# Four attention layers on a graph: chunked prologue, counts for layer 2 from layer 0, and a repeat loop in units of 128 rows

**Profile.** How to read it: one execution, slowest core, us unless ns; L and a number is a source line. 1 busy time by engine, 2 the same in 40 slices (tenths; PEclk the granted TensorE clock), 3 DMA queues, 4 the chain that set the end, 5 groups by cost and what they waited for, 6 DMA issues and landing times.

```text
span 4324.1 us, 96787 instructions
## 1 busy us (share of the span) xinstructions
PE 4138.4 (96%) x42322; PEld 4106.4 (95%) x42322; DVE 3730.6 (86%) x8069; ACT 1056.1 (24%) x1637; POOL 6.5 (0%) x31
## 2 busy tenths in 40 slices
PE   4899999999989999999979999999996799999999
PEld 4899999999989999999979999999995799999999
DVE  5788878888889999999978888888887899999998
ACT  4566666666401111111111101101101100000000
POOL 0000000000000000000000000000000000000000
PEclk6899999999989999999989999999998899999999
DMA  6788888888400000000010000000000000000000
GB/s 190 225 264 259 258 264 259 265 257 263 151 11 16 13 16 16 11 16 16 11 50 14 11 16 14 11 16 14 11 11 8 11 15 15 16 16 16 12 15 13
DMA packets 367268, 333.48 MB, mean 77 GB/s; under 512 B 12800, under 2 KB 359168, under 8 KB 366848
## 3 DMA queue, kind: packets, MB, share of 16 engines
q1 hardware_dynamic: 366848, 327.34, 24.2%
HBM read 305.93 MB, written 21.36 MB: 76 GB/s over the span
## 4 chain that ended last, share of the span: by engine, by line
PE 94%; issue 4%; ACT 2%; DVE 1%; POOL 0%; ACTq 0%; POOLq 0%; DVEq 0%
PE acc L862 86%; PE acc L869 2%; PE ps_pack L814 2%; PE ps_wh L789 2%; PE ps_wh L781 1%; ACT e L942 1%; ACT hT L948 0%; DVE t L525 0%; PE ps_bc L838 0%; ACT wh L954 0%; ACT diag L995 0%; ACT xnew L1020 0%; POOL packer L414 0%; DVE xnew L677 0%; DVE q L632 0%
## 5 line engine op out<-in xcount | busy, mean ns | idle before, releaser
L862 PE MATMUL acc<-vals,q 128*128 128x129 f32 x33280 | 3881.8, 277 | 34.0 <-DVE q L632 34.0
L862 PEld LDWEIGHTS acc<-vals,q 128*128 128x128 f32 x33280 | 3779.2, 192 | 44.7 <-DVE q L632 28.4
L632 DVE SCALAR_TENSOR_TENSOR q<-rrow,R,mask 128x512 f32<-128x512 f32 x4160 | 2969.1, 748 | 306.6 <-PE acc L862 97.8
L965 ACT ACTIVATE adj_bf<-adj_int,threshold 128x1024 bf16<-128x1024 int32 x480 | 546.2, 1147 | 262.0 <-PE ps_pack L814 252.4
L604 DVE TENSOR_SCALAR mask<-bits 128x512 uint16<-128x512 uint16 (+1 forms) x2080 | 442.7, 288 | 19.1 <-ACT taurow L1002 10.4
L1020 ACT ACTIVATE xnew<-acc,rec 128x128 f32<-128x128 f32 x192 | 54.5, 366 | 893.3 <-DVE rec L658 893.3
L814 PEld LDWEIGHTS ps_pack<-packer,adj_bf 128*128 128x128 bf16 x4096 | 176.7, 97 | 10.3 <-issue 3.4
L814 PE MATMUL ps_pack<-packer,adj_bf 128*128 128x32 bf16 x4096 | 180.3, 177 | 1.2
L942 ACT ACTIVATE e<-xnew,nm,rs 128x128 f32<-128x128 f32 x228 | 93.7, 483 | 247.8 <-DVE nm L471 247.8
L948 ACT ACTIVATE hT<-ps_wh 128x512 f32<-128x512 f32 x65 | 38.8, 597 | 444.0 <-PE ps_wh L781 444.0
L781 PE MATMUL ps_wh<-ident,e 128*128 128x128 f32 x260 | 48.4, 317 | 82.1 <-ACT e L942 82.1
(11 more groups left out here) (100 smaller groups left out, 737.7 us busy)
## 6 DMA issues: line engine op xcount, KB each, us to landing
adj_int<-in_adj_dram SPq DMA_DIRECT2D x512, 512.0 KB, 4.7
rrow<-rows_of_layers SPq DMA_DIRECT2D x60, 256.0 KB, 3.2
xin<-x_between_layers SPq DMA_DIRECT2D x33, 256.0 KB, 2.7
x_between_layers<-xnew SPq DMA_DIRECT2D x32, 256.0 KB, 2.6
xin<-in_x_dram SPq DMA_DIRECT2D x24, 256.0 KB, 5.3
x_of_layer<-xnew SPq DMA_DIRECT2D x17, 256.0 KB, 2.3
wh_of_layer<-wh SPq DMA_DIRECT2D x1, 4096.0 KB, 15.9
xin<-x_of_layer SPq DMA_DIRECT2D x16, 256.0 KB, 2.8
```

Of the source, the lines that this page charges most:

```text
L632: nc.vector.scalar_tensor_tensor(q[:, j % RING, :], rrow[:, g.parity, :], column(R, c * JC + j), mask[:, buf, j, :], ALU.max, ALU.mult).th ...
L862: last = nc.tensor.matmul(a[:, b // 2, at:at + F + 1], q[:, j % RING, b * P:(b + 1) * P], vals[:, t, :], start=(t == 0 and b % 2 == 0), st ...
L965: nc.scalar.activation(adj_bf[:, to, :, :], adj_int[:, slot, :, :], ACT.Sigmoid, scale=STEEP, bias=threshold[:, 0:1]).then_inc(adj_binary, 1)
```

**Timings so far.**

| What | Value |
|---|---|
| median of 3 runs | 4327.49 us (4324.77 to 4327.91) |
| the profiled execution's own time | 4326.3 us |
| span of that execution | 4324.1 us |
| PE busy | 4138.4 us (96%) |
| DVE busy | 3730.6 us (86%) |
| ACT busy | 1056.1 us (24%) |
| chain that ended last | PE 94%, of it the sweeps' products (line 862) 86% |
| counts, line 869: 4096 products | 111.5 us busy on PE |
| packing, line 814: 4096 products | 180.3 us busy on PE |
| start of the sweeps of layers 0, 1, 2, 3 | 130.8, 1230.6, 2202.7, 3397.8 us |

**Task.**

```python
h = jnp.maximum(_layernorm(x), 0.0)
h = h @ W
e = leaky_relu((h @ a_src)[:, None] + (h @ a_dst)[None, :], 0.2)
valid = (adj > 0) & (h.sum(axis=1) != 0)[None, :]
att = softmax(where(valid, e, NEG), axis=1)
att = where(valid, att, 0.0)
L = valid.sum(axis=1)
attention = where(att >= 1e-4, att, 0.0) * L[:, None]
attention = where((att.max(axis=1) > 1e-4)[:, None], attention, 0.0)
x = x + elu(h + attention @ h)
```

**Change tried.**

- Prologue: `x` is loaded in 4 chunks of 2048 rows into `vals`; statistics and normalisation are done per chunk on DVE, transposes and projection alternate between two PSUM buffers, and only the first two chunks of group 0's mask are packed there. Each later chunk is packed two chunks ahead of its use.
- Pieces of `adj` are 128 rows by 1024 columns instead of 512 by 256. ACT turns them into +-1 with `Sign`, and its accumulated sums give the degree of each row.
- Layer 2's counts are these degrees, used where all nodes are valid; the products on line 869 go. If a node is invalid, all rows are repeated.
- The repeat loop goes over units of 128 rows (up to 64, at least one). ACT copies the unit's part of the unpacked mask, and the unit's own counts are made in the loop.
- `r` is spread over partitions by a product of its broadcast column with the identity; `values` works on 4 tiles at a time; the sums of layer 2's features are taken in layer 1's sweep.

```diff
-            def diagonal(sw, g, n):
-                col = [r, tau][n]
-                for b in range(BLOCKS):
-                    last = nc.scalar.activation(diag[:, b, :], ident[:, :], ACT.Copy,
-                                                scale=col[:, bass.ds(g.value * BLOCKS + b, 1)])
...
+            def spread(columns, to):
+                for b in range(columns.shape[1]):
+                    last = nc.tensor.matmul(to[:, b * P:(b + 1) * P], columns[:, b:b + 1].broadcast_to([P, P]),
+                                            ident[:, :], start=True, stop=True)
+                return last
...
-                nc.vector.tensor_tensor(vals[:, t, 0:F], wh[:, t, :],
-                                        D[:, t].rearrange("p (t o) -> p t o", o=1).broadcast_to([P, JC, F]),
-                                        ALU.mult).then_inc(vals_ready, 1)
+            def values(t0):
+                t = slice(t0, t0 + SUB)
+                nc.vector.tensor_tensor(vals[:, t, 0:F], wh[:, t, :],
+                                        D[:, t].rearrange("p (t o) -> p t o", o=1).broadcast_to([P, SUB, F]),
+                                        ALU.mult).then_inc(vals_ready, 1)
...
-                    if kind == "counted" and j == JC - 1:
-                        for n in range(JC):
-                            for b in range(BLOCKS):
-                                at = 2 * (F + 1) + b
-                                last = nc.tensor.matmul(a[:, 0, at:at + 1], mask_fp8[:, c % 2, n, b * P:(b + 1) * P],
-                                                        validb[:, c * JC + n:c * JC + n + 1], start=False,
-                                                        stop=(c == CHUNKS - 1 and n == JC - 1), skip_group_check=True)
...
+                nc.scalar.activation(adj_bf[:, n % BIN_RING, :], adj_int[:, n % ADJ_RING, :], ACT.Sign,
+                                     bias=threshold[:, 0:1],
+                                     accum_out=degree_parts[:, v * BLOCKS + n % BLOCKS, n // BLOCKS:n // BLOCKS + 1])\
+                    .then_inc(adj_binary, 1)
...
+            first_transposes(0)
+            for v in range(GROUPS):
+                if v + 1 < GROUPS:
+                    first_transposes(v + 1)
+                first_project(v)
+                if v % BATCH == BATCH - 1:
+                    pack(0, v // QP, v % QP - (BATCH - 1))
...
+            first_statistics(0)
+            for c in range(CHUNKS):
+                if c + 1 < CHUNKS:
+                    first_statistics(c + 1)
+                first_normal(c)
...
+                    if g.layer == 1 and g.value >= 2 and t == 5:
+                        sums_of_wh(g.value - 2, 1)
...
+            def sweep_of_unit(u):
+                nc.vector.tensor_copy(columns_2[:, 0:1], r[:, u.tiles])
+                nc.vector.tensor_copy(columns_2[:, 1:2], tau[:, u.tiles]).then_inc(unit_columns, 1)
...
+                for c in range(CHUNKS):
+                    dve.wait_ge(unit_mask_ready, u.value * CHUNKS + (c + 1))
+                    for t in range(c * JC, (c + 1) * JC):
+                        redo.did(nc.vector.scalar_tensor_tensor(kept_of_unit[:, t, :], tau_of_unit, column(s2_of_2, t),
+                                                                mask_of_unit[:, t, :], ALU.is_le, ALU.mult))
+                    if c + 2 < CHUNKS:
+                        unpack_for_unit(c + 2)
+                    redo.settle()
+                    for t in range(c * JC, (c + 1) * JC):
+                        if t >= UNIT_RING:
+                            dve.wait_ge(unit_q_used, u.value * KT + (t + 1 - UNIT_RING))
+                        nc.vector.scalar_tensor_tensor(q_of_unit[:, t % UNIT_RING, :], r_of_unit, column(R, t),
+                                                       kept_of_unit[:, t, :], ALU.max, ALU.mult)\
+                            .then_inc(unit_q_ready, 1)
...
+                    with act.Fori(0, act.value_load(redo_units[0:1, 0:1], min_val=1, max_val=KT)) as value:
+                        u = Rows(2, value, unit=True)
+                        sweep_of_unit(u)
+                        outputs_of_unit(u)
```

More of the change, by code:

```diff
@@ L54, with __init__, tile @@
 RMAX = bass.bass_isa.ReduceOp.max
[L59 to L113, removed]
+class Rows:
+    def __init__(self, layer, value, unit=False):
+        self.layer, self.value, self.unit = layer, value, unit
+        self.blocks = 1 if unit else BLOCKS
+        self.parity = 0 if unit else value % 2
+        self.half = value if unit else value // 2
+        self.tiles = bass.ds(value, 1) if unit else slice(value * BLOCKS, (value + 1) * BLOCKS)
+        self.to = REPROJECT if unit else layer + 1
+        self.swept = None if unit else layer * GROUPS + value
+    def tile(self, b):
+        return self.tiles if self.unit else slice(self.value * BLOCKS + b, self.value * BLOCKS + b + 1)
+class Steps:
     def __init__(self, eng, sem):
@@ L296, in _, with load_piece, load_rows, store @@
                     sp.dma_start(a_sb[:, k, c:c + 1], avs[k][c * F:(c + 1) * F, :]).then_inc(weights_in, 16)
[L298 to L307, removed]
+            for c in range(1, CHUNKS):
+                load_x(c)
+            def load_piece(v, n):
+                need(sp, adj_binary, v * PIECES + n + 1 - ADJ_RING)
+                sp.dma_start(adj_int[:, n % ADJ_RING, :], adj_pieces[v, n // BLOCKS, n % BLOCKS])\
+                    .then_inc(adj_in[n % ADJ_RING], 16)
+            for i in range(LEAD * QP):
+                load_piece(0, i)
+            sources = [x, xs, xs, x3]
+            targets = [xs, xs, x3, out]
+            def load_rows(k, v):
+                sp.dma_start(xin[:, :, :], by_group(sources[k])[v]).then_inc(x_in[k][v % 2], 16)
+            def store(g):
+                sp.wait_ge(x_new[g.layer], g.value + 1)
+                sp.dma_start(by_group(targets[g.layer])[g.value], xnew[:, :, :]).then_inc(x_out[g.layer][g.parity], 16)
+            def load_next_rows(g):
+                sp.wait_ge(x_out[g.layer][g.parity], g.half * 16 + 16)
+                load_rows(g.layer, g.value + 1)
+            def store_r(k):
                 sp.wait_ge(rT_copied, k + 1)
@@ new lines, in transfers_and_pieces @@
+            def transfers_and_pieces(g, before):
+                for i in range(PIECES):
+                    if g.value < LAST and i == 12:
+                        if before is None:
+                            store_r(0)
+                        load_row(0, g.value + 1)
+                    if before and i == 22:
+                        store(before)
+                    if before and i == 27:
+                        load_next_rows(before)
+                    v, c = ahead(g.value, i // QP)
+                    if v <= LAST:
+                        load_piece(v, c * QP + i % QP)
@@ L340, in _, with transfers @@
+            def transfers(g, before):
+                if before is None:
+                    store_r(g.layer)
+                if g.value < LAST:
+                    load_row(g.layer, g.value + 1)
+                if before:
+                    store(before)
+                    load_next_rows(before)
+            for k in range(LAYERS):
+                load_rows(k, 0)
                 if k == 2:
                     sp.wait_ge(wh_ready[2], GROUPS)
-                    sp.dma_start(wh2.rearrange("(t p) f -> p t f", p=P), wh[:, :, :])\
-                        .then_inc(redo_stored, 16)
@@ new lines, in chunk @@
+            def chunk(g, c, between):
+                dve.wait_ge(mask_ready, g.swept * CHUNKS + (c + 1))
+                for j in range(JC):
+                    t = c * JC + j
+                    if g.value == 0 and t % SUB == 0:
+                        values(t)
+                        if t == 0:
+                            dve.wait_ge(row_ready, g.layer + 1)
+                            dve.wait_ge(R_ready, g.layer + 1)
+                    need(dve, q_used, g.swept * KT + t + 1 - RING)
+                    nc.vector.scalar_tensor_tensor(
+                        q[:, j % RING, :], rrow[:, g.parity, :], column(R, t), mask[:, c % 2, j, :],
+                        ALU.max, ALU.mult).then_inc(q_ready, 1)
+                    between(t)
@@ L711, in finish @@
[L711 to L716 removed]
+                    if g.layer == 2:
+                        steps.did(nc.vector.tensor_copy(den[:, g.tiles], den4[:, :]))
+                    steps.did(nc.vector.tensor_tensor(den4[:, :], den4[:, :], none4[:, :], ALU.add))
+                elif n == 3 and g.layer == 2:
+                    steps.did(nc.vector.reciprocal(recs[:, g.tiles], den4[:, :]))
+                elif n == 3:
+                    nc.vector.reciprocal(rec4[:, :], den4[:, :]).then_inc(scales_ready, 1)
+                else:
+                    nc.vector.tensor_tensor(kappa4[:, :], recs[:, g.tiles], degree[:, g.tiles], ALU.mult)\
+                        .then_inc(scales_ready, 1)
@@ new lines, in outputs @@
+            def outputs(g, b):
```

(259 more changed lines are left out.)

948 lines of the change are left out of this document (397 added, 551 removed).

**After the run.** The kernel now needs 6.3% less time.

The kernel after takes 4052.32 us (median of 4 runs, 4051.75 to 4052.86) against 4326.77 us before (median of 4): a ratio of 0.9366, 95% interval 0.935 to 0.9382. The loop after layer 2 went over one unit.

What follows compares the result with a forecast made beforehand. TensorE was taken to bound the four sweeps. Terms: 105 (layer 2) + 38 (prologue) - 5 (layer 0) + 50 (repeat) + 18 (starts) = 206 us less, so 4120 us, 8 in 10 between 4075 and 4197 us.

Steps and rivals of the forecast that it cites:

- 105 forecast: Sweep of layer 2: with counts taken from sums in layer 0 it should run like layer 1, 105 us less.
- The prologue was put at 90 to 95 us: Prologue: in overlapping chunks, PE's 62.48 us, less half the packing, behind the start gives 90 to 95 us.
- the forecast said 38: Prologue: groups that go one after the other would overlap in chunks, 38 us less.
- a start of 28 us: Prologue: TensorE's work was put behind a start of some 28 us.
- Layer 0 was forecast 5 us longer: Sweep of layer 0: the 128 packing products that move in from the prologue cost some 5 us.
- credited with 68 us: After and between sweeps: 50 us less for the repeat and some 18 us less over four layer starts.
- early rows have the most neighbours: Repeat loop: one unit held likeliest, since rows early in the matrix have by far the most neighbours.
- 51 us less was forecast (44 instead of 95): Repeat's filter and scores: for one unit, 128 operations of 128x128 at most 347 ns each, 44 us instead of 95.
- the small steps around them: Repeat: copies and smaller steps around filter and scores stay serial, so 151.1 us become about 101.
- 50 were forecast: Repeat: 151.1 us become about 101 with one unit of 128 rows, 50 us less.
- the 18 us for the starts: Four layer starts: shorter reduction in layer 2's, quicker first values, no diagonal, earlier logarithm constants, some 18 us less.
- The scenario given for a slower kernel: Repeat loop: four serial units of some 75 us add 225 us, about 4345 us; slower was given 0.07.

**Why the forecast had the right sign and most of the mechanism, and was 68 us too small.**

The forecast lacked 20.6 us in the prologue, 24.7 us in layer 0's sweep, 20.4 us in the repeat and the layers' starts, and 2.6 us in layer 2's sweep.

**The main cause of the measured 274 us, with 107.6 us the largest part of them, was forecast, and rightly sized.** TensorE sets the time of the sweeps, and layer 2 paid for 4096 products whose counts can be had from sums in layer 0. Its sweep fell from 1044.31 to 936.75 us, 107.6 us against 105 forecast, and is now as long as layer 1's (936.32 us). With only those products cut to 64 in the old kernel, which leaves most of the counts out, it took 4220.7 instead of 4326.3 us: 105.6 us less. VectorE, 882 us busy of 937, stayed just below.

**The prologue was put at 90 to 95 us and took 72.24 us: the step that failed took TensorE's busy 62.48 us as the work to be done.** Those microseconds were measured at a mean granted clock of 0.64, between the two levels of 1.2 and 2.4 GHz, because TensorE stood idle between the groups; with overlapping chunks the clock is 0.94 and the projection of a group takes 1.06 instead of 2.10 us. All of TensorE's busy time in the new prologue is 37.7 us. Filling the idle time of the old prologue with useless products, without any overlap, raised the clock behind its start from 0.57 to 0.98 and made it 19.1 us shorter. If the two parts simply add, which no run shows, 39.5 of the 58.6 us are left for the overlap, the packing that moved and the start; the forecast said 38 for these alone. That nearness is partly luck: its own terms, 62.48 us less some 5 us of packing behind a start of 28 us, add up to some 85 us and not to 90 to 95, and the groups' products begin at 24.5 us and not at 28. Nor was TensorE the floor it was taken for: from there to the first sweep it is busy for 34.8 of 47.7 us, and ACT for 41.2 us. The Trainium skill, in "TensorE: Matmul & The Clock Gate", section "What's actually happening", has the rule: "the default state is throttled, and activity releases the throttle." This trace agrees: 0.57 with the waits, 0.98 with them filled.

**Layer 0 was forecast 5 us longer and became 19.7 us shorter: the packing was priced by the number of its products alone.** Only 128 more products were reckoned with, but their order costs too. Two batches of 8 products for four tiles took 4.14 us with the tiles, one batch of 16 takes 4.06 us. Put back to single pieces, the new kernel took 4083.0 instead of 4052.3 us, and layer 0's sweep 1087.7 instead of 1056.4 us: 23.2 us of more busy time on TensorE, with 248 turns more between the sweep's products and the packing, and 8.2 us of idle time, a wait for the copy of the packed words that batches keep off TensorE's path. Without the batches the total would have lain inside the forecast's range. What part of a turn is the change between float32 and bfloat16 products, and what the wait of a weight load, was not separated.

**The repeat and the layers' starts were credited with 68 us and gave 88.4 us.** That one unit of 128 rows suffices was right; whether for the reason given, that early rows have the most neighbours, no run shows, since the loop goes at least once. The filter and the scores were sized well as a difference: 51 us less was forecast (44 instead of 95). From the first filter to the last score, less the unpacking in between, they took 34 us (8 runs of 16 operations, 4.29 us each) instead of 85 us, 51 us less as well. Both were put some 10 us too long, since durations were added up: operations of 351 ns start every 0.27 us after, those of 745 ns every 0.66 us before, and the same 0.08 us for each of 128 operations cancels. The step that failed held the small steps around them to be as long as before. The loop as a whole went from 118.5 to 58.0 us, 60.6 us less. The number of units is known 12.1 us after the sweep instead of 21.5 us, 9.4 us less, so the two brought 70.0 us where 50 were forecast (a part of the 9.4 us was foreseen in the 18 us for the starts, which take in the logarithm's earlier constants). The starts of layers 1, 2 and 3 are 2.6, 11.8 and 4.0 us shorter, 18.4 us against 18 forecast; layer 2's mostly since the 8.68 us reduction is spread over layer 1's sweep. These numbers are read from the two timelines; no run changed one of these steps alone.

**The scenario given for a slower kernel was mispriced.** Four units were said to bring 4345 us, at 75 us each; forced to four, the kernel took 4212.7 us (one run), 53.5 us for each further one. But the loop gains by repeating fewer rows, not by doing a row more cheaply: four units take some 218 us (58 us + 160.4 us) where the old loop did the same 512 rows in 118.5 us. By these numbers, an estimate, about 5 units more would give all the 274 us back.

**What to carry to other kernels.**

Price work that moves out of a stretch with idle TensorE at the clock of the stretch it will be in, and read the granted clock beside each busy time before adding busy times up. On a saturated TensorE count not only products but also how often it turns from one stream to another, and look at which copy the first product of a batch waits for. When a loop with a data-dependent count is cut into smaller units, ask the price of one unit and of as many as the old unit held.

**What the runs showed that was not expected.**

Useless products made a kernel faster: 128 of them in the old prologue gave 18.3 us, since the granted clock went from 0.57 to 0.98. Putting the packing back to single pieces cost 31.4 us in the sweep rather than the 20 us expected for the turns, mostly because 14 of the chunks' first pieces then waited for ACT, and TensorE with them for 8.2 us.
